# Blocked attention: the turn of a head's sums in the fourth key step, the next head's value products from the fifth

### What is the reference?

```python
scores = jnp.einsum('bhqd,bhkd->bhqk', Q, K_blk) * SCALE     # BLOCK = 64 keys
m_new = jnp.maximum(m, scores.max(axis=-1, keepdims=True))
corr = jnp.exp(m - m_new)
exp_scores = jnp.exp(scores - m_new)
chunk_sum = exp_scores.sum(axis=-1, keepdims=True)
l_new = chunk_sum * corr + chunk_sum
out_new = out * corr + jnp.einsum('bhqk,bhkd->bhqd', exp_scores, V_blk)
...
out / l
```

### What does the change do?

For the blocked attention the turn moves from step 4 to step 3 of the next head, ahead of that head's first value products. Those go to other steps: step 3 two tiles to none, step 6 one to two, step 0 of the next head one to two. The turn now opens its accumulation itself (`start`), the first value tile waits for the copy of the turned sums in step 4, and ScalarE takes that copy after the exponentials of step 3.

```diff
-    value_tiles = {3: (0, 1), 4: (2,), 5: (3,), 6: (4,), 7: (5,), 8: (6,), 9: (7,)} if blocked else {3: (0, 1), 5: (2, 3), 7: (4, 5), 9: (6, 7)}
+    value_tiles = {4: (0,), 5: (1,), 6: (2, 3), 7: (4,), 8: (5, 6), 9: (7,)} if blocked else {3: (0, 1), 5: (2, 3), 7: (4, 5), 9: (6, 7)}
...
-                if x_ == 5 and c != 0:
+                if x_ == (4 if blocked else 5) and c != 0:
                     t.wait_ge(out_read, n.of(1))
                 values(n, x_)
                 if c != 0:
                     values(n.at(-1), x_ + NTB)
-                if x_ == 4 and c != 0:
-                    turn_out(n.at(-1), False)
+                if x_ == (3 if blocked else 4) and c != 0:
+                    turn_out(n.at(-1), blocked)
...
-                if x_ == 4 and c != 0:
+                if x_ == (3 if blocked else 4) and c != 0:
                     take_turned(n.at(-1))
```

### Where does the old version spend its time?

The page is one execution under the profiler, slowest core; times in us unless marked ns, Lnnn a source line. Parts: engine busy times, 40 slices in busy tenths (PEclk is TensorE's granted clock), DMA queues, the critical chain, the costliest instruction groups (busy, mean ns, idle before and its releaser), DMA issues.

```text
span 2581.1 us, 64062 instructions
## 1 busy us (share of the span) xinstructions
PE 2032.8 (79%) x19949; PEld 1145.3 (44%) x20012; DVE 1828.4 (71%) x3668; ACT 1323.7 (51%) x2738; POOL 558.6 (22%) x1128
## 2 busy tenths in 40 slices
PE   4449884678888778549999995549999999999745
PEld 3336552467777543223444443323333333333434
DVE  5855657655655556748888874559999999999471
ACT  3311114543333220225777774428888888888512
POOL 3322233034444300201111111001112111111303
PEclk9755557989999979878999997669999999999877
DMA  2342210000000000031111110041111111111001
GB/s 58 78 120 68 68 45 18 6 3 0 0 0 0 1 9 0 11 110 30 33 31 33 35 25 4 4 113 39 40 40 38 37 38 40 39 37 34 22 0 33
DMA packets 140880, 86.61 MB, mean 34 GB/s; under 512 B 67338, under 2 KB 120211, under 8 KB 140756
## 3 DMA queue, kind: packets, MB, share of 16 engines
q1 hardware_dynamic: 140756, 84.95, 12.9%
HBM read 57.01 MB, written 27.26 MB: 33 GB/s over the span
## 4 chain that ended last, share of the span: by engine, by line
PE 56%; DVE 24%; issue 7%; ACT 6%; DMA 2%; SPq 2%; POOL 2%; DVEq 0%; POOLq 0%; ACTq 0%; another core or an unknown queue 0%; PEldq 0%
PE psum L2132 13%; PE psum L2110 11%; PE psum L2121 7%; DVE ba_blockmax L2371 5%; DVE X L1296 3%; PE psum L2141 2%; PE psum L659 2%; DVE dn_arena L939 1%; ACT tt_sg L1649 1%; DVE tt_aT L1704 1%; PE psum L648 1%; PE psum L682 1%; PE psum L1620 1%; PE psum L1611 1%; PE psum L411 1%
## 5 line engine op out<-in xcount | busy, mean ns | idle before, releaser
L2371 DVE TENSOR_REDUCE ba_blockmax<-psum 128x16 f32<-128x1024 f32 x512 | 602.3, 1218 | 34.3 <-PE psum L2110 31.7
L2214 ACT ACTIVATE ba_pt<-psum 128x512 f32<-128x512 f32 x1024 | 551.0, 599 | 71.0 <-PE psum L2121 53.0
L2110 PE MATMUL psum<-ba_ks,ba_qs 64*128 64x512 bf16 x1024 | 341.9, 414 | 41.3 <-DMA ba_ks<-ba_kstk 21.1
L2373 DVE TENSOR_REDUCE sa_negmax<-psum 128x1 f32<-128x1024 f32 x256 | 304.3, 1221 | 85.8 <-PE psum L2110 77.9
L2214 ACT ACTIVATE sa_pt<-psum 128x512 f32<-128x512 f32 x512 | 269.8, 599 | 116.4 <-remote 58.9
L2132 PE MATMUL psum<-ba_pt,ba_vh 128*32 128x256 f32 x4096 | 314.5, 390 | 0.1
L2121 PE MATMUL psum<-ba_qs,ba_ks 64*128 64x512 bf16 x1024 | 313.3, 381 | 0.8 <-ACT ba_pt L2214 0.8
L2110 PE MATMUL psum<-sa_ks,sa_qs 96*128 96x512 bf16 x512 | 207.1, 410 | 31.7 <-DMA sa_ks<-sa_kstk 24.7
L2110 PEld LDWEIGHTS psum<-ba_ks,ba_qs 64*128 64x128 bf16 x1024 | 113.0, 149 | 233.2 <-issue 230.5
L2121 PE MATMUL psum<-sa_qs,sa_ks 128*128 128x512 bf16 x449 | 170.4, 383 | 1.8 <-ACT sa_pt L2214 1.6
L2132 PEld LDWEIGHTS psum<-ba_pt,ba_vh 128*32 128x32 f32 x4096 | 92.3, 108 | 154.7 <-issue 146.7
(11 more groups left out here) (476 smaller groups left out, 3889.3 us busy)
## 6 DMA issues: line engine op xcount, KB each, us to landing
ba_qs<-ba_qstk SPq DMA_DIRECT2D x128, 48.0 KB
ba_ks<-ba_kstk SPq DMA_DIRECT2D x128, 48.0 KB
dn_pst<-dn_arena SPq DMA_DIRECT2D x32, 128.0 KB, 2.4
dn_tst<-dn_arena SPq DMA_DIRECT2D x8, 512.0 KB, 5.8
dn_arena<-dn_tst SPq DMA_DIRECT2D x8, 512.0 KB, 4.4
dn_arena<-dn_pst SPq DMA_DIRECT2D x8, 512.0 KB, 5.9
ba_qs<-ba_qstk SPq DMA_DIRECT2D x128, 32.0 KB
ba_ks<-ba_kstk SPq DMA_DIRECT2D x128, 32.0 KB
```

The costliest lines, as they stand in the source:

```text
L2110: last = nc.tensor.matmul(bank(2 * slot + h), qs[b][0:KP, :].rearrange("p (a r) -> p r a", r=NTB)[:, r, :], ks[b][0:KP, h * HALF:(h + 1) * ...
L2214: nc.scalar.activation(pt[x_][:, :, h * P:(h + 1) * P].rearrange("p j (a m) -> p j a m", m=2), bank(4 + slot).rearrange("p (a j m) -> p j ...
L2371: ins = nc.vector.tensor_reduce(blockmax[g][:, r, :], src.rearrange("p (n s) -> p n s", s=BLOCK), AXX, ALU.max, negate=True)
L2373: ins = nc.vector.tensor_reduce(negmax[g][:, r:r + 1], src, AXX, ALU.max, negate=True)
```

### How long did it take before?

| | us |
|---|---|
| median of 3 runs | 2584.36 (2582.66 to 2586.03) |
| the profiled execution, its own time | 2582.86 |
| its span | 2581.1 |
| TensorE matmuls (PE), busy | 2032.8 (79%) |
| VectorE (DVE), busy | 1828.4 (71%) |
| ScalarE (ACT), busy | 1323.7 (51%) |
| 1800 to 2300, within the blocked attention, 100 us at a time | PE 97.4 to 97.6, DVE 94.5 to 94.8, ACT 86.4 to 87.1 busy; granted clock 1.00 |

### Faster or slower?

Change in run time: +0.93%.

The changed kernel takes 2609.35 us (median of 4 runs, 2603.12 to 2613.94), the kernel before in the same measurements 2585.2 us (2582.66 to 2586.9): a ratio of 1.0093, 95% interval 1.0069 to 1.0116. The change is slower by 24 us, about 0.9%. The profiled execution took 2603.12 us, the shortest of the four; its span is 2601.3 us.

The account below looks back on a forecast made before the run. The prediction took the bank exchange between equally loaded TensorE and VectorE to bound the blocked attention. Losses of 0.9 us against today's 0.40 and perhaps 0.1 made about 0.45 us more a head, 29 us over 64 heads: 2613 us, range 2591 to 2636.

Parts of the forecast that it names:

- VectorE's readiness for the row scores decides, not the amount of work: Blocked attention: TensorE's 1.16 us step matches VectorE's 1.17 us reduction, so only the uneven steps decide; the change keeps all work.
- TensorE's early finish is lost in step 5: TensorE ends step 4 at 9.18 us but must wait in step 5 for the reduction of step 3, at 9.30.
- The way to a faster time: TensorE need not wait in step 5; VectorE's 0.40 us stall goes, no later ones appear: about 2565 us, chance 0.10.
- VectorE loses 0.4 us behind the doubled step 6: Row scores of step 7 come at 13.2 us, VectorE is done at 12.8: 0.4 us lost.
- it loses 0.5 us behind the doubled step 0: Row scores of step 1 come at 16.2 us, VectorE is ready at 15.7: 0.5 us lost.
- 0.9 us stand against 0.5 today: Per head, 0.9 us lost against today's 0.40 and perhaps 0.1 elsewhere: about 0.45 us more, 29 us over 64 heads.
- the earlier turned sums bound nothing: On ScalarE: it gets its turned sums earlier, which bounds nothing; no size given.

### Why was the prediction right in direction and range, and where a term was off?

The main cause: TensorE and VectorE hand two pairs of banks to and fro, and have about as much to do in a step (in the kernel before, TensorE 1.16 us for scores and one value tile, 2008.46 to 2009.62, and VectorE 1.17 us for a reduction, three in 3.52). The change put two value tiles into step 6 and into step 0, where VectorE has little or no extra work (a reciprocal of 0.19 us ahead of step 0), and each makes the next row scores late. VectorE's waits for row scores rose from 0.32 us a head (15.3 us in 48 waits over 500 us) to 0.66 us (31.2 us in 93 waits, 47 heads). The difference, 0.34 us by 64 heads, is 22 us; the two profiled executions are 20 us apart, the medians 24 us. With the step loads changed but the turn left in its old place the kernel took 2602.7 us; with the turn moved but steps 6 and 0 back to one tile, and three tiles in step 4, 2585.21 us, like the kernel before (2585.47 us in those runs).

- *That VectorE's readiness for the row scores decides, not the amount of work:* right. With VectorE's maxima taken over half of the scores the old and the new order took 2571.05 and 2572.04 us. The trace shows matmuls busy 97% of the steady stretch in the kernel before (487.35 of 500 us), and 98% (488.60) with the halved maxima, where a head takes 10.19 rather than 10.35 us. So that share told nothing of what was left to gain. The Trainium skill, "Perfetto Trace Analysis", section "Identifying the Most-Contended Engine", says that matmul busy share is not a good measure of how close a kernel is to roofline; these two numbers agree.
- *That TensorE's early finish is lost in step 5:* right, and small. With nothing but the turn in step 3 and one tile in step 4, TensorE stands 0.16 us for the reduction of step 3. The way to a faster time, that it would not have to wait there, did not come about. When one doubled step was moved to step 4, that early time was used: TensorE then waited for VectorE once a head, not twice (12.9 us in 49 waits with steps 4 and 6 doubled, 21.4 us in 94 in the changed kernel).
- *That VectorE loses 0.4 us behind the doubled step 6:* right; 0.36 us.
- *That it loses 0.5 us behind the doubled step 0:* the term that was too large; 0.31 us. The forecast took the scores of step 0 at 0.80 us from a head of the kernel before in which the pairs of scores did not run together. One head in three is like it; in the other two they took about 0.67 us. In the changed kernel they took 0.58 us (2012.99 to 2013.57). That is 0.22 us less, and 0.5 less 0.22 is about the 0.31 us that was measured.
- *That 0.9 us stand against 0.5 today, about 0.45 us more a head, 29 us in all, 2613 us:* measured were 0.66 against 0.32 us of waits, 24 us, 2609.35 us. Both levels were put about 0.2 us too high, today's because 0.40 us was read from a single head and 0.1 added for waits elsewhere that no row showed; that the two errors offset each other in the difference is luck. The written sum is also off: 0.9 less 0.5 is 0.4 us a head, which gives 26 us and 2610 us. The gain on one side is as forecast: the 0.40 us wait ahead of step 5 is gone.
- *That the earlier turned sums bound nothing:* right as far as it was shown; the early turn without the doubled steps 6 and 0 gave a ratio of 0.9998 (0.9987 to 1.0009) to the kernel before. ScalarE's waits rose from 37.1 to 60.0 us in 500 us there, at no cost.

The Trainium skill, "Perfetto Trace Analysis", section "Optimization Strategy", advises to find the gaps on the engine that matters and the instruction whose semaphore ends them, and says that a gap that repeats on an engine that should be full can mean that SBUF or PSUM lacks room for the next tile (the number of buffers, the size of tiles). Here the gaps repeat in every head (48 in 500 us before, 93 after), ended by the row scores, which have two slots; the part on the semaphore agrees. That more slots would close them was not tried.

### What carries over to other kernels?

When two nearly full engines pass a few buffers to and fro, lay each engine's uneven work beside the other's: a second value tile was free right after VectorE's minima (step 4), and was followed by a wait of 0.3 to 0.4 us in steps 6 and 0, where VectorE had little but its steady reduction. Count the waits per round on the engine that reads, not only their sum: one wait a head had become two. Moving the end of a chain (here the turn) earlier is worth nothing where nobody waits for it.

### What did the runs show that was not expected?

Two doubled steps at 4 and 6 with the early turn took 2577.35 us, 0.26% less than the kernel before (0.9965 to 0.9984), though VectorE's shown wait, 0.36 us a head, is no shorter than the 0.32 us of before. What got shorter are the three reductions of steps 0 to 2. They take 3.44 us there; two heads of the kernel before, one after the other:

```profile
2004.09 3.51 DVE L2371 TENSOR_REDUCE ba_blockmax<-psum 128x16 f32<-128x1024 f32 x3
...
2014.44 3.70 DVE L2371 TENSOR_REDUCE ba_blockmax<-psum 128x16 f32<-128x1024 f32 x3
```

In the steady stretch of the kernel before two heads of three look like the first and one like the second. A row like these can hold gaps too short to be listed, so some waiting may be hidden in it. That this is the whole of the gain was not shown, nor why the reductions follow each other faster.

The time that TensorE needs for the four score matmuls of a step is not fixed. In one head of the changed kernel they took 0.79 us behind a wait for VectorE (2006.00 to 2006.79), and 0.57 us without one (2010.26 to 2010.83). But step 4 of the same head, with no such wait, took 0.73 us (2007.36 to 2008.09), so what the wait by itself costs was not shown.
